# Six of the sixteen sums of a block added in PSUM by a product with the identity, and copied back by ScalarE

### What does this kernel compute?

```python
q, k, v = (feats @ W.T + b for W, b in ((Wq, bq), (Wk, bk), (Wv, bv)))   # each to (head, node, 32)
sim = jnp.einsum('hed,hed->eh', q[:, c, :], k[:, r, :]) * scale          # one row per edge, r -> c
m = jax.ops.segment_max(sim, c, num_segments=bs)
p = jnp.exp(sim - m[c])
s = jax.ops.segment_sum(p, c, num_segments=bs)
out_e = (p / s[c]).T[..., None] * v[:, r, :]
agg = jax.ops.segment_sum(out_e.transpose(1, 0, 2).reshape(-1, 256), c, num_segments=bs)
return agg @ Wo.T + bo
```

### What was edited?

Six chunks of each block, named by (group, chunk), get a second product: the identity with the old sums, accumulated on the one-hot product in PSUM. ScalarE copies the total over the old sums. The other ten are added by VectorE as before. TensorE's products of (1, 1) and (1, 2) move from the end of a period to the start of the next. Only the first attention layer (`dots`) changes.

```diff
@@ -1212,6 +1212,7 @@
     RING = 2 * SG
     BANKS = 3 if dots else 4
     IDLE_TURNS = 14
+    ADDED_IN_PSUM = ((0, 1), (0, 2), (1, 1), (1, 2), (2, 3), (3, 0)) if dots else ()
     BANK = ((0, 1, 2, 0), (1, 2, 0, 1)) if dots else ((0, 1, 2, 3), (0, 1, 2, 3))
     BACK = ((2, 2, 5, 3), (3, 3, 3, 3)) if dots else ((4, 4, 4, 4), (4, 4, 4, 4))
 
@@ -1354,8 +1355,24 @@
                     act.wait_ge(s_near, g + 1)
                     nc.scalar.activation(lanes_of, lanes_of, ACT.Relu, bias=1.0, scale=-1.0).then_inc(s_cols, 1)
 
+                held = [None]
+
+                def put_sum(block, q, j):
+                    n = G * block.group(q) + j
+                    tile = tile_registers(nc, mybir.EngineType.Activation, k.tile_ia, block.group(q) * G, G)[j]
+                    act.wait_ge(s_sums, n + 1)
+                    nc.scalar.copy(tile_ap(sums, tile), ps_sums[:, BANK[q % 2][j], 0:sum_w]).then_inc(s_added, 1)
+
                 def period(old, new, after, i, first):
                     s = old.s if old else 0
+                    earlier = None
+                    if old and old.n:
+                        earlier = held[0] if old.v else Block16(old.a - 1, 1, 2)
+                    held[0] = old
+
+                    def put(block, q, j):
+                        if block and (q, j) in ADDED_IN_PSUM:
+                            put_sum(block, q, j)
                     if old:
                         if old.n:
                             act.wait_ge(s_chain, s)
@@ -1364,8 +1381,10 @@
                             .then_inc(s_passes, 1)
                     if after:
                         name_rows(after)
+                    put(earlier, 1, 1)
                     if new:
                         turned_lanes(new, 2)
+                    put(earlier, 1, 2)
                     if old:
                         lanes(old, 0)
                         act.wait_ge(s_passed, s + 1)
@@ -1373,6 +1392,8 @@
                             act.wait_ge(s_carry, s)
                         nc.scalar.copy(carries[:, 1, :, :], pass_back[:, :, 1:])
                         nc.scalar.copy(carries[:, 0, :, :], pass_on[:, :, 0:SB]).then_inc(s_carries, 1)
+                    put(earlier, 2, 3)
+                    put(earlier, 3, 0)
                     if new:
                         turned_lanes(new, 3)
                     if old:
@@ -1388,9 +1409,11 @@
                                              scores[:, old.v, :, :].rearrange("p (q j) h -> p q j h", q=SG), ACT.Exp,
                                              scale=scale).then_inc(s_weight, 1)
                         lanes(old, 2)
+                    put(old, 0, 1)
                     if new:
                         if after:
                             turned_lanes(after, 0)
+                    put(old, 0, 2)
                     if old:
                         lanes(old, 3)
                     if new:
@@ -1409,6 +1432,9 @@
                 for q in range(2):
                     turned_lanes(Block16(0, 0, 0), q)
                 periods(act, period)
+                for q, j in ADDED_IN_PSUM:
+                    if q:
+                        put_sum(Block16(NS // 2 - 1, 1, 2), q, j)
 
             @block.tensor
             def _(pe):
@@ -1441,6 +1467,8 @@
                 def sum_up(block, q, *chunks):
 
                     g = block.group(q)
+                    if any((q, j) in ADDED_IN_PSUM for j in chunks):
+                        tiles = tile_registers(nc, mybir.EngineType.PE, k.tile_ia, g * G, G)
                     if 0 in chunks and q == 0:
                         if block.n:
                             pe.wait_ge(s_added, G * g - BACK[0][0] + 1)
@@ -1453,8 +1481,15 @@
                     for j in chunks:
                         if not (block.n == 0 and q * G + j < (BANKS if q == 0 else BACK[q % 2][j])):
                             pe.wait_ge(s_added, G * g + j - BACK[q % 2][j] + 1)
-                        nc.tensor.matmul(ps_sums[:, BANK[q % 2][j], 0:sum_w], is_lane[:, q, j, :],
-                                         values[:, q, j, :], start=True, stop=True).then_inc(s_sums, 1)
+                        total = ps_sums[:, BANK[q % 2][j], 0:sum_w]
+                        if (q, j) in ADDED_IN_PSUM:
+                            nc.tensor.matmul(total, is_lane[:, q, j, :], values[:, q, j, :], start=True, stop=False)
+                            pe.wait_ge(s_added, G * g + j)
+                            nc.tensor.matmul(total, k.ident[:, :], tile_ap(sums, tiles[j]), start=False,
+                                             stop=True).then_inc(s_sums, 1)
+                        else:
+                            nc.tensor.matmul(total, is_lane[:, q, j, :], values[:, q, j, :], start=True,
+                                             stop=True).then_inc(s_sums, 1)
 
                 def turn_scores(block):
                     pe.wait_ge(s_stage, block.s + 1)
@@ -1482,12 +1517,14 @@
                     def no_rows(j):
                         pass
                     rows = rows_of_query(new, 1) if new else no_rows
-                    sums_of(earlier, 1, 3)
+                    sums_of(earlier, 1, 1 if dots else 3)
                     if old:
                         pe.wait_ge(s_local, s + 1)
                         nc.tensor.transpose(back[:, :, 0:SB], line[:, 0:1], k.ident[:, :])
                         nc.tensor.transpose(ahead[:, :, 1:], line[:, P - 1:P], k.ident[:, :]).then_inc(s_ends, 1)
                     row_of(rows, 0, 1)
+                    if dots:
+                        sums_of(earlier, 1, 2, 3)
                     sums_of(earlier, 2, 0)
                     row_of(rows, 2)
                     sums_of(earlier, 2, 1, 2)
@@ -1524,7 +1561,8 @@
                     row_of(rows, 2)
                     sums_of(old, 1, 0)
                     row_of(rows, 3)
-                    sums_of(old, 1, 1, 2)
+                    if not dots:
+                        sums_of(old, 1, 1, 2)
                     if new:
                         turn_scores(new)
 
@@ -1532,7 +1570,7 @@
                 query_rows(Block16(0, 0, 0), 0)
                 periods(pe, period)
                 last = Block16(NS // 2 - 1, 1, 2)
-                sum_up(last, 1, 3)
+                sum_up(last, 1, *((1, 2, 3) if dots else (3,)))
                 sum_up(last, 2, *range(G))
                 sum_up(last, 3, *range(G))
 
@@ -1618,7 +1656,7 @@
                             tiles[0] = tiles_of(block, q)
 
                     def sums_of(block, q, j):
-                        if block:
+                        if block and (q, j) not in ADDED_IN_PSUM:
                             add(block, q, j, tiles[0][j])
 
                     tiles_next(earlier, 1)
@@ -1722,7 +1760,8 @@
                 for q in range(1, SG):
                     tiles = tiles_of(last, q)
                     for j in range(G):
-                        add(last, q, j, tiles[j])
+                        if (q, j) not in ADDED_IN_PSUM:
+                            add(last, q, j, tiles[j])
 
 
 @phase
```

### Where does the old version spend its time?

How to read it: one execution, slowest core, us unless ns; L and a number is a source line. 1 busy time by engine, 2 the same in 40 slices (tenths; PEclk the granted TensorE clock), 3 DMA queues, 4 the chain that set the end, 5 groups by cost and what they waited for, 6 DMA issues and landing times. The chain is left out here.

```text
span 3944.0 us, 62606 instructions
## 1 busy us (share of the span) xinstructions
PE 2978.3 (76%) x11602; PEld 1931.6 (49%) x11603; DVE 2995.8 (76%) x6089; ACT 2093.1 (53%) x4688; POOL 2168.2 (55%) x2219
## 2 busy tenths in 40 slices
PE   4788855555586877777745777773589999999898
PEld 3677733333454555555433444541234444444556
DVE  8999855555466999999886777778668888888545
ACT  3799933333314556565126666662147777777321
POOL 2777667777666666666217777770025555555100
PEclk9999977777788999899977777776789999999899
DMA  4003033333325666667324444451246666666500
GB/s 141 7 15 44 21 92 102 105 102 103 82 83 178 195 195 196 190 197 194 70 63 122 123 121 123 119 116 14 104 130 173 177 176 175 178 174 178 140 0 33
DMA packets 286536, 468.36 MB, mean 119 GB/s; under 512 B 103465, under 2 KB 191887, under 8 KB 286329
## 3 DMA queue, kind: packets, MB, share of 16 engines
q0 software_dynamic: 127360, 355.00, 32.3%
q1 hardware_dynamic: 141637, 88.68, 8.8%
q10 hardware_dynamic: 17470, 23.95, 1.8%
HBM read 425.87 MB, written 41.87 MB: 119 GB/s over the span
## 5 line engine op out<-in xcount | busy, mean ns | idle before, releaser
L2074 POOL DMA_INDIRECT x_nodes<-dst_table,m_idx x440 | 416.8, 947 | 587.4 <-ACT m_idx L2082 296.8
L1320 POOL DMA_INDIRECT l_gathered<-xl_table,l_idx x448 | 465.2, 1038 | 254.1 <-issue 135.3
L1320 POOL DMA_INDIRECT l_gathered<-value_key_table,l_idx x448 | 450.6, 1006 | 232.5 <-issue 130.8
L1794 PE MATMUL l_ps_sums<-l_values,l_is_lane 128*128 128x257 f32 x880 | 320.2, 526 | 253.5 <-ACT l_values L1770 253.2
L1187 POOL DMA_INDIRECT l_gathered<-h_table,l_idx x440 | 417.1, 948 | 166.0 <-issue 111.4
L2176 PE MATMUL m_ps_sums<-x_nodes 128*128 128x512 f32 x880 | 467.2, 613 | 6.0 <-ACT x_nodes L2105 4.2
L1456 PE MATMUL l_ps_sums<-l_values,l_is_lane 128*128 128x272 f32 x896 | 354.8, 536 | 102.0 <-DVE sums L1591 53.3
L2163 PE MATMUL m_ps_hidden<-src_parts,m_lane_is 128*128 x880 | 417.7, 556 | 5.1 <-issue 3.7
L554 PE MATMUL ps_place<-place_chunks,place_lanes 128*128 128x440 f32 x1664 | 366.8, 377 | 67.9 <-ACT place_chunks L523 40.3
L1591 DVE TENSOR_TENSOR sums<-sums,l_ps_sums 128x264 f32 (+1 forms) x896 | 377.8, 422 | 48.5 <-PE l_ps_sums L1456 16.4
L1456 PE MATMUL l_ps_sums<-x_nodes 128*128 128x264 f32 x896 | 285.9, 433 | 148.7 <-ACT x_nodes L1343 71.6
(11 more groups left out here) (346 smaller groups left out, 6111.7 us busy)
## 6 DMA issues: line engine op xcount, KB each, us to landing
l_lane_row<-lane_rows_a SPq DMA_DIRECT2D x224, 128.0 KB, 3.4
m_lane_row<-lane_rows SPq DMA_DIRECT2D x88, 160.0 KB, 3.9
l_gathered<-value_key_table,l_idx POOLq DMA_INDIRECT x448, 3.9
l_gathered<-xl_table,l_idx POOLq DMA_INDIRECT x448, 2.8
l_gathered<-h_table,l_idx POOLq DMA_INDIRECT x440
x_nodes<-dst_table,m_idx POOLq DMA_INDIRECT x440, 3.9
x_table<-x_nodes ACTq DMA_DIRECT2D x2, 3328.0 KB, 12.8
value_key_table<-p_slots SPq DMA_DIRECT2D x26, 256.0 KB, 2.0
```

Source lines behind the costliest of these rows:

```text
L1320: pool.indirect_dma_start(gathered[:, c, j, :], None, table, bass.IndirectOffsetOnAxis(idx[:, c, j:j + 1], 0))\
L1794: nc.tensor.matmul(ps_sums[:, G * u + j, 0:width], is_lane[:, u, j, :], values[:, u, j, :], start=True, stop=True).then_inc(s_sums, 1)
L2074: pool.indirect_dma_start(gathered[:, c, :], None, table, bass.IndirectOffsetOnAxis(idx[:, u, j:j + 1], 0))\
```

### How long did it take before?

| | before |
|---|---|
| time, median of 3 | 3945.06 us (3942.55 to 3945.48) |
| profiled execution, its own time | 3945.98 us |
| its span | 3944.0 us |
| first attention stage, its one-hot sums (L1456), first to last start | 1253.5 to 1917.3 us |
| 1450 to 1550 us: PE, DVE, ACT, POOL busy | 75.1, 93.3, 60.1, 67.4 us |
| 1450 to 1550 us: granted TensorE clock | 0.98 |
| 1650 to 1750 us: PE, DVE, ACT, POOL busy | 77.9, 91.7, 58.0, 65.6 us |
| 1650 to 1750 us: granted TensorE clock | 0.90 |

### What was expected?

The gather loop, 23.8 of 24.1 us a block, was taken to bound the stage. About 7 us there and perhaps 3 at its end could be won; 5 of the 10 were taken back: 3940 us, range 3922 to 3965.

### What happened to the run time?

New time over old: 1.0236, so slower.

| | before | after |
|---|---|---|
| time, median | 3945.27 us (3942.55 to 3949.49, 4 runs) | 4038.91 us (4038.11 to 4039.5, 4 runs) |
| ratio to before, 95% interval | | 1.0236 [1.0219, 1.0254] |
| span of the profiled execution | 3944.0 us | 4036.8 us |
| first attention stage, last start of a one-hot product | 1917.3 us | 2012.0 us |

The account below looks back on a forecast made before the run.

Parts of the forecast that it names:

- The loop through the gathers, 23.8 us a block: First attention stage: gathers, landing, scoring and weighing, 14.8 + 4.0 + 2.9 + 2.1 us, nearly explain a block's 24.1 us.
- At most some 10 us can be won: GpSimd's waits for a late VectorE: about 0.25 us a block, 7 us in the stage, perhaps 3 us at its end.
- Six products cost TensorE 1.8 us a block: Six more products a block on TensorE in the first attention stage, about 0.3 us each, 1.8 us.
- ScalarE's copies cost about 0.45 us each and hand over the turned scores 1.5 to 2 us late: Six ScalarE copies a block, 2.7 us; ScalarE waits in mid-block, so turned scores come perhaps 1.5 to 2 us later.
- VectorE's freed 2.5 us should just pay for the new chain: Six additions of 0.415 us leave VectorE each block, 2.5 us, offsetting the late turned scores; 67 us in all.
- The rival named for the slower side: TensorE in order and late ScalarE hold VectorE past third group's landing: 0.8 us a block, 3967 us; slower side 0.25.

### Why was the prediction wrong?

The prediction was 3940 us, between 3922 and 3965, and the time was 4038.91. The main cause is one line of the change: `pe.wait_ge(s_added, ...)` between the two products. TensorE works its queue in order, so it stands until VectorE or ScalarE has written the sum before, with all its later work behind it. A kernel with this wait and none of the rest (all sixteen additions on VectorE, no identity product, no ScalarE copy) took 4033.79 us, 87.7 us over before; two of the products also come a period later in it, as in the change. With six ScalarE copies instead of six additions, no identity products and the old sums left out, the kernel took 4010.70 us with the wait on TensorE and 3951.55 us with the same wait on ScalarE. A slower clock is not the main cause: the granted TensorE clock between 1260 and 1910 us was 0.93 both before and after, and 0.89 in the kernel of 3951.55 us.

- **The loop through the gathers, 23.8 us a block, is what sets the pace, and no addition lies in its last part.** This held. VectorE still needed 2.87 us from the third group's scoring to the weighing that frees the next gather, and GpSimd's wait for the weighing grew by 90 us where the time grew by 94.
- **At most some 10 us can be won.** Nothing was. With six ScalarE copies, no identity products, the old sums left out and no wait on TensorE, VectorE was busy 548.7 us of the 650 between 1260 and 1910 us, against 598.4 before, and the kernel took 5.5 us more. How much of that is the loop and how much ScalarE's late work was not separated. VectorE's relief was sized too high as well: its additions overlap with what follows (one begins at 1617.29, the next instruction at 1617.63), so six free 6 x 0.34 = 2.0 us a block, not 2.5; its busy time over the whole change fell 47 us, not 67.
- **Six products cost TensorE 1.8 us a block.** Too low for the changed kernel: a product is two matmuls, and TensorE's busy time grew from 2978.3 to 3072.8 us, 94.5 / 28 = 3.4 us a block. Five reads of four tile numbers a block on TensorE's sequencer, 0.33 us each, 1.65 us, were not counted at all; they were never run alone, but the kernel of 4033.79 us has none of them. And the load is not what hurt: with six such products added to the kernel before, on fixed rows and with nothing new to wait for, it took 3948.61 us, 3.3 us more.
- **ScalarE's copies cost about 0.45 us each and hand over the turned scores 1.5 to 2 us late.** The copies took 378 ns, but six reads of tile numbers on ScalarE, 0.31 us each, were not counted, and ScalarE stood 231.8 us ahead of the copies. The lateness is there: TensorE waited for ScalarE's copy of the scores in every block, 25.2 us in all, and VectorE 21.2 us for the turned scores behind it. With products on fixed rows and ScalarE copies but no wait on TensorE the kernel took 3969.41 us, 24.1 us more; without the products, 5.5. So products and copies together cost more than their 3.3 and 5.5 us apart; why was not found.
- **VectorE's freed 2.5 us should just pay for the new chain.** This is the step that failed. The chain (a product waits for the sum before it) was seen, but no price was worked out for TensorE standing in it. TensorE's other work stood behind the waits: in the kernel with the wait alone VectorE waited 107.3 us for TensorE, only 31.0 of it for the six products themselves, 51.0 for the other ten and 25.3 for the carried maxima and the turned scores. In the changed kernel VectorE waited 5.95 us in the block read and reached the third group about 3.5 us after it had landed (an estimate: its last gather started at 1601.49, and landing took 4.0 us in the block of before). The rival named for the slower side, TensorE waiting in order and a late ScalarE together, was this very mechanism, at 0.8 us a block and 3967 us; its lateness was too small by a factor of four.

What each part costs beside the others is not additive. With the wait kept, ScalarE copies gained 23 us over VectorE's additions where no identity product was made (4033.79 to 4010.70), and lost 30.5 us against VectorE's copies where it was (4008.38 to 4038.91). The moving of two products into the next period was never tried alone. It was in every kernel that was slower by more than 4 us, also in the one of 3951.55 us, where it cost little unless VectorE's relief hid a part; and in the kernel with the wait alone over half of a block's growth came in its first group, where nothing was moved.

### What carries over to other kernels?

A wait in the queue of an engine that feeds several chains is priced by all that stands behind it (here 76 of 107 us), not by the two instructions that it orders: look at what comes next in that engine's program order, and whom it feeds. Accumulating onto old sums in PSUM (the memory that TensorE writes) saves VectorE an addition but makes TensorE a link of a serial chain it was outside of; before, it could run ahead of the sums. And where a gather loop sets the pace, ask first when the next gather may start: an engine's busy time outside that stretch buys nothing, and its lateness costs at once when it passes the landing.

### What did the runs show that was not expected?

More matmuls sped up the others. With six more products a block and nothing else, the granted clock between 1260 and 1910 us was 0.99 against 0.93, and the 128x264 one-hot products took 404 ns on the mean against 431. Groups of that kernel, 1260 to 1910 us:

```profile
L1459 PE MATMUL l_ps_sums<-x_nodes 128*128 128x264 f32 x861 | 267.6, 404 | 115.4 <-ACT x_nodes L1343 62.5 <-DVE sums L1594 51.5 <-issue 1.2
```

The Trainium skill (TensorE: Matmul & The Clock Gate, "What's actually happening") says that "the default state is throttled, and activity releases the throttle"; the rise from 0.93 to 0.99 agrees. In the kernel with the wait alone the clock over the same stretch was 0.88, with TensorE busy 495.4 us of the 650 against 504.6 before. The busy time alone does not settle it: with ScalarE's copies and no wait on TensorE it was 507.8 us, and the clock 0.89.

The blocks of the changed kernel have several lengths. Windows of two that follow each other:

```profile
1586.76:1614.03 27.27, 22.46 (x100) 15.79 (x98) 20.95 (x36) 16.40 (x43) 16.10 (x17) 0.94 0.58 173
1614.03:1643.36 29.33, 24.07 (x100) 16.96 (x98) 20.97 (x36) 16.41 (x43) 16.02 (x16) 0.88 0.53 161
```

The other engines are busy alike in both; the longer one has the lower clock, and in it VectorE waited 3.27 us for one ScalarE copy where it waited 1.11 us in the other. In its timeline TensorE's products just ahead of that copy are slow: four query-row matmuls take 1.91 us (start 1624.72) and the own product of a chunk 1.09 us (start 1626.42), where the same ones took 1.03 and 0.61 us in the shorter block (starts 1596.97 and 1597.83). Once matmuls are links of a serial chain, their clock is part of its length.
